# A transformer block on eight cores: cumulative chunk sums on TensorE in place of eight state additions, with moves in the engines' orders

**Profile.** One profiled execution on the slowest core, in us unless ns is written; L12 is line 12 of the kernel. 1 busy time (PEld: TensorE's weight loads), 2 busy tenths in 40 slices (PEclk: granted clock), 3 DMA queues, 4 the chain that ended last, 5 costly groups with the idle time before them and its releaser, 6 DMA issues.

```text
span 96.0 us, 2392 instructions; the slowest of 8 cores (94.4 to 96.0 us)
## 1 busy us (share of the span) xinstructions
PE 86.3 (90%) x920; PEld 75.9 (79%) x920; DVE 73.8 (77%) x176; ACT 62.6 (65%) x112; POOL 54.0 (56%) x64
## 2 busy tenths in 40 slices
PE   3950699999999999999999999969999999999970
PEld 3940698999885999889898889849888888888850
DVE  0149998699899399999529999998998589395551
ACT  5120799699999999999994447520575737786000
POOL 7203543679499639858952894288004401999410
PEclk9999555999999999999999999999999999999999
DMA  2979999999999100000000000000000000000033
GB/s 42 167 230 319 283 349 363 309 323 324 358 341 256 42 10 0 0 0 0 7 0 0 7 3 0 7 0 0 0 7 3 0 0 7 0 0 0 0 109 109
DMA packets 4131, 9.54 MB, mean 99 GB/s; under 512 B 404, under 2 KB 2068, under 8 KB 3608
## 3 DMA queue, kind: packets, MB, share of 16 engines
q1 hardware_dynamic: 4120, 9.40, 31.7%
HBM read 8.87 MB, written 0.52 MB: 98 GB/s over the span
## 4 chain that ended last, share of the span: by engine, by line
PE 72%; DVE 12%; DMA 5%; POOL 3%; issue 3%; ACT 1%; SPq 1%; POOLq 0%; DVEq 0%
PE bank L1107 28%; PE bank L1273 6%; PE bank L1076 5%; PE bank L1274 5%; PE bank L1024 5%; PE bank L1118 5%; DMA ba<-in_b_attn 5%; PE bank L1153 4%; PE bank L1293 3%; PE bank L1291 3%; POOL state L359 2%; PE bank L1053 2%; PE bank L1063 2%; PE bank L1203 1%; PE bank L1174 1%
## 5 line engine op out<-in xcount | busy, mean ns | idle before, releaser
L342 POOL TENSOR_TENSOR turned<-turned 128x512 f32<-128x512 f32 x10 | 15.5, 1552 | 1.5 <-DVE turned L692 1.5
L1273 PE MATMUL bank<-n_hi,w 128*128 128x256 f16 x64 | 14.1, 273 | 0.0
L1274 PE MATMUL bank<-n_lo,w 128*128 128x256 f16 x64 | 14.1, 272 | 0.0
L1024 PE MATMUL bank<-mean_mat 128*128 128x128 f32 x66 | 12.7, 358 | 1.5 <-POOL mean_mat L318 1.5
L692 DVE TENSOR_TENSOR turned<-bank,rope 128x1024 f32<-128x1024 f32 x10 | 12.2, 1219 | 1.3 <-PE bank L1107 0.9
L1024 PEld LDWEIGHTS bank<-mean_mat 128*128 128x128 f32 x66 | 11.8, 268 | 1.6 <-POOL mean_mat L318 1.5
L1107 PE MATMUL bank<-wa_hi,n_hi 128*128 128x256 f16 x80 | 12.5, 280 | 0.0
L383 POOL TENSOR_TENSOR wa<-n 128x512 f16<-128x512 f32 x7 | 8.9, 1297 | 5.8 <-ACT n L566 5.8
L1107 PE MATMUL bank<-wa_lo,n_hi 128*128 128x256 f16 x80 | 12.0, 273 | 0.0
L1107 PE MATMUL bank<-wa_hi,n_lo 128*128 128x256 f16 x80 | 12.0, 273 | 0.0
L348 POOL TENSOR_TENSOR n_lo<-o,n_hi 128x512 f16<-128x512 f32 x7 | 8.4, 1206 | 5.8 <-DVE n_hi L678 5.8
(11 more groups left out here) (123 smaller groups left out, 196.8 us busy)
## 6 DMA issues: line engine op xcount, KB each, us to landing
x_sb<-in_x SPq DMA_DIRECT2D x8, 256.0 KB, 7.3
wf<-in_w_up SPq DMA_DIRECT2D x1, 1024.0 KB, 10.4
wmod<-in_w_mod_b SPq DMA_DIRECT2D x1, 1024.0 KB, 14.8
wf<-in_w_gate SPq DMA_DIRECT2D x1, 1024.0 KB, 16.9
wf<-in_w_down SPq DMA_DIRECT2D x1, 1024.0 KB, 19.1
wmod_t<-in_w_mod_a SPq DMA_DIRECT2D x1, 512.0 KB, 6.1
wa<-in_w_qg SPq DMA_DIRECT2D x1, 512.0 KB, 8.4
wa<-in_w_k SPq DMA_DIRECT2D x1, 256.0 KB, 8.1
```

The costliest lines, as they stand in the source:

```text
L342: nc.gpsimd.tensor_tensor(pairs(rot[:, u % 2]), pairs(rot[:, u % 2]), pairs(neg[:, u % 2])[:, :, ::-1], ALU.add)\
L1024: nc.tensor.matmul(bank[2][:, 3 * P:4 * P], mean_mat[:], mean_mat[:], start=start, stop=True, skip_group_check=True)
L1273: nc.tensor.matmul(dst[:, e], w[:, c, ee], h2_hi[:, i, c], start=c == 0, stop=False)
L1274: last = nc.tensor.matmul(dst[:, e], w[:, c, ee], h2_lo[:, i, c], start=False, stop=c == DC - 1)
```

**Timings so far.**

| | us |
|---|---|
| Median of 3 runs (lowest, highest) | 97.03 (96.59, 97.19) |
| Profiled execution, its time | 97.82 |
| Profiled execution, span of the slowest core | 96.0 |
| TensorE busy | 86.3 (90%) |
| VectorE busy | 73.8 (77%) |
| ScalarE busy | 62.6 (65%) |
| GpSimd busy | 54.0 (56%) |
| TensorE's share of the chain that ended last | 72% |
| VectorE's share of that chain | 12% |

**Task.**

```python
def step(carry, inp):
    S, Z = carry
    qi, ki, vi, gi = inp
    S = S + jnp.einsum('bhtd,bhte->bhde', ki, vi)
    Z = Z + ki.sum(axis=2)
    num = jnp.einsum('bhtd,bhde->bhte', qi, S)
    den = jnp.einsum('bhtd,bhd->bht', qi, Z)[..., None] + 1e-06
    return ((S, Z), gi * num / den)
...
mod = (_silu(L0_c) @ L0_wmod).reshape(L0_c.shape[0], 6, 1, -1)
sa, ca, ga, sb, cb, gb = ...
h = _layernorm(x, axis=-1) * (1 + ca) + sa
x = x + ga * attention(h)      # q, k: rotary embedding, then elu + 1; v; sigmoid gate
h = _layernorm(x, axis=-1) * (1 + cb) + sb
x = x + gb * (silu(h @ wu.T) * (h @ wg.T)) @ wd.T    # wu, wg, wd: ternary weights, scale = mean |W|
```

**Change tried.**

`sum_kv` makes the sums of the four chunks cumulative within the own group: the sum of a chunk takes all rows of the tile ahead of it, and the rows of its own tile up to its end, in PSUM accumulation. The masked sums are kept for both own groups, and `numerator_states` reads them in place of `state`. One addition of GpSimd, `carry_state`, adds the last cumulative sum of the first own group to the masked prefix sum, and `numerator` of the second own group reads the result. The eight `add_state` calls and `state` go.

Beside this, calls are moved in all lists. The rows of the first two groups are loaded ahead of the biases and `small`, and their statistics stand ahead of the biases' work; of the 18 constant products ahead of the first projection, ten stood ahead of the first turn, two between the first two turns and six behind them; now there are three, six and nine. (Each shows as two records in the profile.) `project_output(0, 1)` goes behind `turn_queries(1)`, the Silu table's load goes ahead of `attention_rows(0, 0)`, and so on.

```diff
-        kv_m = sb("kv_m", [P, 2, TILES * DC, QW])
-        state = sb("state", [P, 1 + OG * CH, DC, QW])
-        pre_state = sb("pre_state", [P, DC, QW])
+        kv_m = sb("kv_m", [P, OG, 2, TILES * DC, QW])
+        pre_state = sb("pre_state", [P, OG, DC, QW])
...
+            load_x(ORDER[0])
+            load_x(ORDER[1])
+            load_biases()
             sp.dma_start(small[:], small_t).then_inc(s_small, 16)
-            load_x(ORDER[0])
-            load_biases()
-            load_x(ORDER[1])
...
-            def add_state(i, n):
...
-                nc.gpsimd.tensor_tensor(state[:, j + 1], state[:, j], kv_m[:, c, DC * s:DC * (s + 1)], ALU.add).then_inc(state_made, 1)
+            def carry_state():
+
+                pool.wait_ge(pre_masked, 1)
+                pool.wait_ge(kv_masked, 2)
+                nc.gpsimd.tensor_tensor(pre_state[:, 1], pre_state[:, 0], kv_m[:, 0, 1, DC:2 * DC], ALU.add).then_inc(carried, 1)
...
-            condition()
             bias_high()
             normalise(0)
+            condition()
             normalise(1)
...
+            gate_tanh(1)
+            down_gates()
+            load_silu()
             attention_rows(0, 0)
             attention_rows(0, 1)
-            gate_tanh(1)
             queries(1)
...
             tile_stats(0)
-            bias_low()
-            condition()
-            spread_condition()
             mean_var(0)
             tile_stats(1)
             mean_var(1)
+            bias_low()
+            condition()
             modulation()
...
+                def chunk_sum(c, s, h, tile, rows, start, stop):
+
+                    for u in range(2):
+                        f = slice(h * P + u * QF, h * P + (u + 1) * QF)
+                        last = nc.tensor.matmul(ps_kv[i][c][QF * u:QF * (u + 1), DC * s + h], k_own[rows, i, tile, f],
+                                                v_ext[rows, i, tile, 2 * h + u], start=start, stop=stop)
+                    return last
+
+                whole, half = slice(0, P), slice(0, CS)
                 for s in range(TILES):
                     for h in range(DC):
-                        for u in range(2):
-                            for c in range(2):
-                                r = slice(CS * c, CS * (c + 1))
-                                f = slice(h * P + u * QF, h * P + (u + 1) * QF)
-                                last = nc.tensor.matmul(ps_kv[i][c][QF * u:QF * (u + 1), DC * s + h], k_own[r, i, s, f],
-                                                        v_ext[r, i, s, 2 * h + u], start=True, stop=True)
+                        for c in range(2):
+                            for tile in range(s):
+                                chunk_sum(c, s, h, tile, whole, True, False)
+                            last = chunk_sum(c, s, h, s, whole if c else half, s == 0, True)
                 last.then_inc(kv_summed, 1)
...
-                pe.wait_ge(state_made, CH * (i + 1))
-                if i == 0:
-                    pe.wait_ge(kv_masked, 2)
-                else:
+                pe.wait_ge(kv_masked, 2 * (i + 1))
+                if i:
...
             turn_output(0, 0)
-            fill_masked()
+            turn_output(0, 1)
             sum_kv(1)
-            turn_output(0, 1)
             project_output(0, 0)
+            turn_queries(1)
             project_output(0, 1)
-            turn_queries(1)
             numerator_states(1)
             numerator(1)
-            turn_norm(0, 0)
```

More of the change, by code:

```diff
@@ L240, in block_kernel @@
         half_projected, half_read = sem("half_projected"), sem("half_read")
-        q_turned, q_copied, kv_summed, kv_masked, state_made = [
-            sem(n) for n in ("q_turned", "q_copied", "kv_summed", "kv_masked", "state_made")]
+        q_turned, q_copied, kv_summed, kv_masked, carried = [
+            sem(n) for n in ("q_turned", "q_copied", "kv_summed", "kv_masked", "carried")]
         num_made, den_made, num_gated, o_made = [sem(n) for n in ("num_made", "den_made", "num_gated", "o_made")]
@@ L288, in _ @@
             load_x(ORDER[3])
-            load_x(ORDER[5])
             sp.dma_start(wa32[:, :, K], w_k.rearrange("p (c n) -> p c n", c=DC)).then_inc(s_wk, 16)
             sp.dma_start(wa32[:, :, V], w_v.rearrange("p (c n) -> p c n", c=DC)).then_inc(s_wv, 16)
+            sp.dma_start(wa32[:, :, 2 * D:4 * D], w_qg.rearrange("p (c n) -> p c n", c=DC)).then_inc(s_wqg, 16)
+            load_x(ORDER[4])
+            load_x(ORDER[5])
             load_rope(0)
-            load_x(ORDER[4])
-            sp.dma_start(wa32[:, :, 2 * D:4 * D], w_qg.rearrange("p (c n) -> p c n", c=DC)).then_inc(s_wqg, 16)
             load_x(ORDER[6])
+            load_x(ORDER[7])
             sp.dma_start(wf32[:, 0], w_up).then_inc(s_wf[0], 16)
-            load_x(ORDER[7])
+            sp.dma_start(mask[:].rearrange("p c n -> p (c n)"), mask_t).then_inc(s_mask, 16)
             sp.dma_start(wmod[:].rearrange("p c n -> p (c n)"), w_mod_b).then_inc(s_wmod_b, 16)
             load_rope(1)
+            sp.dma_start(wo32[:].rearrange("p c n -> p (c n)"), w_out).then_inc(s_wo, 16)
+            sp.dma_start(bo_rows[:], b_out.broadcast_to([P, D])).then_inc(s_wo, 16)
             sp.dma_start(wf32[:, 1], w_gate).then_inc(s_wf[1], 16)
             sp.dma_start(wf32[:, 2], w_down).then_inc(s_wf[2], 16)
-            sp.dma_start(mask[:].rearrange("p c n -> p (c n)"), mask_t).then_inc(s_mask, 16)
-            sp.dma_start(wo32[:].rearrange("p c n -> p (c n)"), w_out).then_inc(s_wo, 16)
-            sp.dma_start(bo_rows[:], b_out.broadcast_to([P, D])).then_inc(s_wo, 16)
             sp.wait_ge(first_made, 1)
@@ L325, in _ @@
             pool.wait_ge(picks_made, 4)
-            nc.gpsimd.memset(state[:, 0], 0.0).then_inc(const_made, 1)
             nc.gpsimd.memset(v_ext[:, :, :, :, QF:QW], 1.0).then_inc(const_made, 1)
@@ L348, in norm_low @@
                 nc.gpsimd.tensor_tensor(n1_lo[:, ORDER[k]], h32[:, k % 2], n1_hi[:, ORDER[k]], ALU.subtract).then_inc(n1_lo_made, 1)
-            def add_state(i, n):
[L352 to L356, removed]
-                else:
-                    pool.wait_ge(const_made, 4)
-                nc.gpsimd.tensor_tensor(state[:, j + 1], state[:, j], kv_m[:, c, DC * s:DC * (s + 1)], ALU.add).then_inc(state_made, 1)
+            def carry_state():
+                pool.wait_ge(pre_masked, 1)
+                pool.wait_ge(kv_masked, 2)
+                nc.gpsimd.tensor_tensor(pre_state[:, 1], pre_state[:, 0], kv_m[:, 0, 1, DC:2 * DC], ALU.add).then_inc(carried, 1)
             def output_weights():
@@ L397, in _ @@
             norm_low(2)
+            norm_low(3)
             add_rope(0)
             add_rope(1)
-            norm_low(3)
             norm_factors(4)
@@ L405, in _ @@
             norm_low(5)
-            norm_low(6)
+            bias_residual(0)
             add_rope(4)
             add_rope(5)
+            norm_low(6)
             norm_low(7)
@@ L411, in _ @@
             add_rope(6)
-            bias_residual(0)
             add_rope(7)
[L414 to L417, removed]
+            bias_residual(1)
             add_rope(8)
             add_rope(9)
[L420 to L423, removed]
+            carry_state()
             inverse_std(0, 0)
             inverse_std(0, 1)
-            bias_residual(1)
             inverse_std(1, 0)
@@ L571, in load_silu @@
                 nc.scalar.activation(table_use[:], silu_scale[:], ACT.Silu).then_inc(table_in, 1)
-            condition()
             bias_high()
             normalise(0)
+            condition()
             normalise(1)
             modulate_first(0)
+            key_weights_high()
             modulate_first(1)
-            key_weights_high()
             value_weights_high()
+            other_weights_high(0)
             normalise(2)
             normalise(3)
+            values(0)
             modulate_first(2)
-            other_weights_high(0)
-            values(0)
+            modulate_first(3)
             other_weights_high(1)
@@ L589, in _ @@
             normalise(5)
+            values(1)
             sign(0)
-            values(1)
-            modulate_first(3)
             modulate_first(4)
+            sign(1)
             exp(0)
@@ L596, in _ @@
             exp(1)
-            modulate_first(5)
             values(2)
-            sign(1)
+            gate_magnitudes()
             normalise(6)
             normalise(7)
+            modulate_first(5)
+            modulate_first(6)
+            exp(2)
+            exp(3)
             values(6)
[L603 to L606, removed]
             sign(2)
-            gate_magnitudes()
-            gate_tanh(0)
             sign(3)
             sign(4)
+            sign(5)
+            gate_tanh(0)
             modulate_first(7)
-            values(3)
+            sum_abs(1)
             exp(4)
             exp(5)
+            values(3)
             sum_abs(2)
-            sign(5)
             sum_abs(3)
@@ L637, in _ @@
```

(105 more changed lines are left out.)

**After the run.** Slower: a run takes 3.0% more time than it did.

The changed kernel takes 99.99 us (median of 4 runs, 99.77 to 100.5) against 97.09 us for the kernel before on the same chip: a ratio of 1.0304, with an interval of 1.026 to 1.0348. It is 2.9 us slower. The forecast was 96.6 us, in a range of 95.5 to 97.9 us.

What follows compares the result with a forecast made beforehand. The prediction took TensorE to bound the kernel. Its terms, -1.6 us at the start, +1.1 us for sums less the wait and +0.1 us for the later residual, gave about -0.4 us: 96.6 us, range 95.5 to 97.9.

Steps and rivals of the forecast that it cites:

- That TensorE bounds the kernel: Whole kernel: TensorE is busy almost to the end, holding 72% of the chain; state additions matter only where it waited.
- The sum's price: Cumulative chunk sums on TensorE: 48 pieces at the prefix sums' pace, about 1.65 us a group against 0.63 us before.
- That the longer sums cost about 1 us a group: Chunk sums of both own groups: 1.0 us more each; with the vanished wait, together about +1.1 us.
- That the wait of 0.86 us for the additions goes: Ahead of the second group's numerators: TensorE's only wait for the state additions, 0.86 us, disappears.
- the residual would come later: VectorE, first group's second residual: delayed because its projection stands behind the turn of the queries; costs perhaps 0.1 us.
- The start: Up to the first projection: earlier rows and statistics, and perhaps an earlier clock rise, gain 1.6 us.
- Both of its premises: Kernel start: first turn at 7.3 us, 3 us earlier; earlier work lifts the clock earlier, shrinking constant products and first projection.
- The way to the other side: Strongest slower case: clock rises no earlier, the start gives 0.2 us, longer sums stand nearly alone; 98.0 us.

**Why the prediction was wrong.**

**The main cause of the 2.9 us is the price of the cumulative chunk sums on an engine that was already full.** TensorE spent 0.63 us on a group's sums in the kernel before and 2.61 us after, 2.0 us more in each of the two groups. Two kernels frame it. With the cumulative sums and the single carried state alone, in the old order of everything, the ratio to the kernel before was 1.0347. With the sums' products as short as before, GpSimd's additions still gone, and ScalarE's gate, scale and early table load taken from ahead of its copies, it was 0.9971, against 1.0304 for the change.

- **That TensorE bounds the kernel, so that GpSimd's work counts only where TensorE waits for it: right.** GpSimd lost 4.3 us of work, and the kernel grew slower.
- **The sum's price, forecast as 1.65 us a group: this step failed.** The prediction took all 48 records of a group's sums (24 f32 products, two records each) for 128 rows high and priced them at the prefix sums' pace of 34 ns. Sixteen of them are 64 rows high. That pace holds for a row of products of one height: with all of them 128 rows high the sums took 1.64 us of busy time. But the change mixes products of 64 and 128 rows and changes height seven times inside a group's sums. Grouped by height, with one change, the same products took 1.79 us, and as the change has them 2.68 us (2.61 us by the chain, which leaves out what overlaps with the next call). So each change of height costs 0.15 us, and seven of them the 1 us a group that was missing from the sum, 2 us in all. Grouping the heights alone brought the ratio from 1.0304 to 1.0091.
- **That the longer sums cost about 1 us a group even at the good pace: right in size.** Grouped, they take 1.79 us of busy time where the old ones took 0.70. So even with the heights grouped the change was a loss, of 0.9%, and not the forecast gain.
- **That the wait of 0.86 us for the additions goes: only in part.** It became a wait of 0.61 us for the residual that reads the reused bank, because the second output projection was moved behind the turn of the queries. In the old order it became a wait of 0.69 us for the copy of the queries. The prediction saw that the residual would come later, and put 0.1 us on it; it did not follow the bank's reuse.
- **The start, forecast at 1.6 us: too large.** Both of its premises came: averaged over the eight cores, the first turn starts at 9.88 us before and 7.06 us after, and the full clock comes at 14.2 us before and 11.7 us after. But the first projection starts at 14.64 us before and 14.15 us after, only 0.5 us earlier. The change put fifteen of the 18 constant products behind the first turn, where eight had been, and on six of the eight cores TensorE then waits another 0.15 to 1.23 us for VectorE's rounding of the modulated rows. This is read from the traces; no run took the start by itself. The prediction also rested on the slowest core's page, where half the clock, 1.2 GHz, lasted until past 16 us and the first projection began at 15.51 us; on the seven other cores it began at 13.99 to 14.95 us. On core 1 even the gain of 0.34 us was gone at the gate row, which waited for the modulation weights' load.
- **The way to the other side, 98.0 us, was a start worth only 0.2 us:** that named the smaller risk. A price of the sums beyond the prefix sums' pace was not among its terms, and the range ended 2 us short.

By the terms: 2 x 1.98 us for the sums, less 0.25 us from the wait, 0.5 us from the start and about 0.5 us in the last stretch, give 2.7 us; 2.9 were measured. In the two profiled executions, averaged over the cores, VectorE's last operation comes 2.3 us later, so the sum holds to about 0.4 us. The last stretch was no term of the prediction, and why it got shorter was not tested.

One thing the changed kernel taught when its sums alone were made as short as before: it returned 1.7 points of the ratio where about 4 were expected. Under the long sums lay a second limit, ScalarE's gate, scale and Silu table load of 1.28 us ahead of a copy, which made TensorE wait 1.74 us once the sums were short. With these three out of the copy's way, the ratio fell by another 1.65 points. The price of the sums is only seen whole when both are out of the way. These runs do not tell what the moved calls are worth inside the change. With short sums and the eight additions back, so that the moves alone were left, the kernel took 100.76 and 101.39 us against 97.07 us.

**What to carry to other kernels.**

Before work goes from an idle engine to the one that bounds the kernel, read what the idle engine's work cost the bound one (here a wait of 0.86 us, not 4.9 us of additions), and price the new work by a row of the same shapes in the same succession. Mixed heights are no such row: keep small products of one height together. Padding the few short ones to full height should do the same (an estimate: the kernel with all products 128 rows high took 1.64 us for its sums, but by summing more rows, not by zeros). Read the start on all cores, not on the slowest, where a late clock can pass for a rule, and ask whether work moved behind an early event fills the time that it won.

**What the runs showed of the hardware.**

A change between products of 64 and of 128 rows costs about 0.15 us at the full clock: 1.64, 1.79 and 2.68 us for none, one and seven changes among 24 f32 products. Within one height a product starts every 59 ns; the first after a change starts 155 to 160 ns after the one ahead of it, and the next 110 ns later. The first of these gaps is a little over the 134 ns that one load of weights takes in the row below, from the view of the changed sums' line, as if the first load after a change ran with nothing beside it. That reading is an inference; the cost is measured.

```profile
L1156 PEld LDWEIGHTS bank<-v_ext,k_own x96: 129/134/137, 51.8 to 63.7; 128*64 128x64 f32 x64, 64*64 64x64 f32 x32
```

In the kernel before, the sums alternate between the upper and the lower 64 rows of the array. Two such products start 13 to 14 ns apart and the next pair 46 ns later, so they took 0.63 us for 32 records, 20 ns each; the prefix sums, which always use all rows, took 34 ns. The Trainium skill, in "TensorE: Matmul & The Clock Gate", "Part 3: Packing small matmuls — row/col tiling", says that a load of weights overlaps a running product only when their row groups differ. The faster pace of the alternating sums agrees with its direction. Its "only" does not hold in these traces: in the kernel with all products 128 rows high, and so with the same rows throughout, a product starts every 59 ns though each of its two loads takes 132 to 137 ns, so the loads overlap there too, and the measurement decides.

A stall can also cost clock, but not on every core. In the changed kernel with short sums and nothing else changed, all eight cores idled 1.55 to 1.75 us; one of them then ran at 1.2 GHz for over 3 us and reached its second numerators some 2 us after the rest. With the eight additions back too, all eight idled 2.33 us; four of them then ran at 1.2 GHz for over 3 us and came to the second group's sums at 62.6 to 63.3 us, the other four at 60.3 to 61.3 us.
